# Embedding look-ups of a recommendation tower on one core: tables loaded whole, narrow first one-hots, transposes moved into the next look-up, a tenth table looked up by TensorE

## The chip, the cores and the metric

The kernel runs on one core of one Trainium2 chip. The metric is the device time of one execution in microseconds (us), as the median over repeated runs. Everything said of single instructions comes from one profiled execution.

## The reference

For 2048 samples, 26 embedding tables of 128 columns are looked up by integer ids; together with a dense vector these make 27 features per sample. All pairwise dot products of the 27 features and the dense vector go through three dense layers. All is float32.

```
e = stack([tbl_0[ids[:, 0]], ..., tbl_25[ids[:, 25]]], axis=1)      # (2048, 26, 128)
all_emb = concatenate([r_bottom_output[:, None, :], e], axis=1)      # (2048, 27, 128)
z = einsum('bfd,bgd->bfg', all_emb, all_emb)[:, triu_i, triu_j]      # 351 pairs
h = concatenate([z, r_bottom_output], axis=1)                        # 479
h = maximum(h @ W_top1 + b_top1, 0); h = maximum(h @ W_top2 + b_top2, 0)
y = h @ W_top3                                                       # (2048, 1)
```

Nine tables have 1000 rows (0, 4, 7, 9, 16, 17, 20, 21, 25), eight have 1250 rows (6 is one of these), eight 12500 and one 125000.

## The kernel before

The batch is cut into 8 pairs of 256 samples, a pair into two tiles of 128 samples (tiles 0 to 15). Features reach the tile `eT` (column = sample, row = embedding dimension) on three ways.

Seventeen tables are **gathered** by POOL: one indirect DMA a table and tile into `e`, 17 a tile, 272 in all, two tiles deep. TensorE turns a group of 3 or 4 gathered blocks at a time (`transposes(t, g)`, five groups a tile) into a PSUM bank of a ring of three, and ACT copies the group into `eT` (`copy_groups`). POOL may gather tile t's group g once tile t-2's group g is transposed.

Nine small tables are **looked up by TensorE**: each is split into 8 chunks of 125 rows; VectorE (DVE) compares the broadcast ids with the row numbers and writes one-hot matrices `oh` (`one_hot`), and TensorE multiplies table chunk by one-hot, twice, for an upper and a lower part of the float32 table (`look_up`, the two matmuls of lines 278 and 280). The parts come from ACT (`upper_parts`, a cast) and DVE (`split`, a subtraction). A call of `look_up` works through a set of tables at once, and ACT then copies the sums from the PSUM tile `look` to `eT` (`copy_looked_up`). Pair 0 has the sets (2, 3 and 4 tables), the other pairs (5 and 4 tables). The one-hots stand in a ring of six slots, five tables wide. The tables themselves pass through a staging tile with three slots, so a load waits on SyncE's queue (SP) until the split of the table three before it is done.

The dense vector is copied by ACT (`copy_bottom`).

Then `grams(t)` makes the dot products of a tile, 128 small matmuls that the trace shows as 256 instructions, each into 32 of the 128 PSUM partitions; DVE moves them out (`pairs`), ACT packs them (`pack`), TensorE transposes them (`z_transposes`), and `layer1`, `layer2`, `layer3` follow, with ACT for the ReLUs and copies. `layer3` has one output column, so it writes one PSUM partition and 256 sample columns.

The order on each engine is written out by hand. On TensorE, after pair 0's look-ups and tile 0's grams come seven rounds, i = 0 to 6; round i handles the pair i+1 with tiles a = 2i+2 and b = 2i+3. It starts with the first set of look-ups of pair i+1, between whose chunks stand the grams of tile 2i+1; then layer 2 of pair i-1, transposes of a, layer 3 of pair i-1, the second set with the other transposes of a and the z transposes between the chunks, and at the end layer 1 of pair i with grams of a and transposes of b between its parts. In the rounds 0 to 5 the end reads:

```
layer1(i, 1, i, halves=[1])
grams(a, range(4, 6))
transposes(b, 2)
grams(a, [6])
transposes(b, 3)
grams(a, [7])
transposes(b, 4)
```

The list `ORDER` gives every PSUM bank of the ring its order of use.

Of the kernel before, what the change touches and what calls it, by code (L numbers as in the profile page):

```python
# [5 lines left out]
SMALL = [0, 4, 7, 9, 16, 17, 20, 21, 25]  # L6
CH = 125


def dlrm_tower(nc, bottom_t, ids, ids_small, tables, small, w1z, w1r, b1, w2, b2, w3, out):  # L10
# [7 lines left out]
    P = 128  # L18
    D, B = bottom_t.shape
    NT, NS = len(tables), len(small)  # L20
    F = 1 + NT + NS
# [5 lines left out]
    GROUPS = len(GROUP)  # L27
    SG = P // FP
# [8 lines left out]
    CMAX = NC[0]  # L37
    assert all(n == CMAX for n in NC)
    SETS = [[(0, 1), (2, 3, 4), (5, 6, 7, 8)]] + [[(0, 1, 2, 3, 4), (5, 6, 7, 8)]] * (PAIRS - 1)

    EARLY = {s: 1 - len(s) % 2 if s[0] else 0 for sets in SETS for s in sets}
    SW = max(len(s) for sets in SETS for s in sets)
    NSLOT = 6
    NIDS = 2
    STAGE = 8
    NST = 3
# [4 lines left out]
    PIECES = [(j, c, min(STAGE, NC[j] - c)) for j in range(NS) for c in range(0, NC[j], STAGE)]  # L51

    def pieces_to(j):
        return sum(p[0] <= j for p in PIECES)


    SEQ = [(i, s) for i in range(PAIRS) for s in range(len(SETS[i]))]
    LEN = [max(NC[j] for j in SETS[i][s]) for i, s in SEQ]

# [8 lines left out]

    def banks(i, s):
        return (len(SETS[i][s]) + 1) // 2  # L70
# [6 lines left out]
    ORDER = [("t", t, g) for t in range(2) for g in range(GROUPS)]  # L77
    for i in range(LP):
        a, b = 2 * i + 2, 2 * i + 3
        ORDER += [("h2", i - 1)] * (i > 0) + [("t", a, 0), ("t", a, 1)] + [("y", i - 1)] * (i > 0)  # L80
        ORDER += [("z", 2 * i), ("t", a, 2), ("t", a, 3), ("z", 2 * i + 1), ("t", a, 4), ("h1", i, 0)]
        ORDER += [("t", b, 0), ("h1", i, 1), ("t", b, 1)]
        if i < LP - 1:
            ORDER += [("t", b, g) for g in range(2, GROUPS)]
# [5 lines left out]
    with ctx:  # L90
# [12 lines left out]
        shared = sb("shared", [P, NST * STAGE * D], fp32)  # L103
        stage = shared[0:CH].rearrange("p (n c d) -> p n c d", n=NST, c=STAGE)
# [4 lines left out]
        ids_b = sb("ids_b", [P, NIDS, SW, NP], i32)  # L109
        oh = sb("oh", [CH, NSLOT, SW, NP + 8], fp32r)  # L110
        z = sb("z", [P, 2, FP * F], fp32)
        zc = sb("zc", [P, 2, F * O2], fp32)
        zT = sb("zT", [KP, KT, NP], fp32)
        w1zs = sb("w1zs", [KP, KT, N1], fp32)
        w1rs = sb("w1rs", [D, N1], fp32)
        w3s = sb("w3s", [P, C2], fp32)
        b1s = sb("b1s", [P, C1], fp32)
        b2s = sb("b2s", [P, C2], fp32)
        ends = [0, C1 * NP, (C1 + C2) * NP, (C1 + C2) * NP + C1 * N2, (C1 + C2 + 2) * NP + C1 * N2]
        assert ends[4] <= NST * STAGE * D  # L120
        h1 = shared[:, 0:ends[1]].rearrange("p (c b) -> p c b", c=C1)
        h2 = shared[:, ends[1]:ends[2]].rearrange("p (c b) -> p c b", c=C2)
        w2s = shared[:, ends[2]:ends[3]].rearrange("p (c n) -> p c n", c=C1)
        y = shared[0:1, ends[3]:ends[4]].rearrange("p (k b) -> p k b", k=2)
# [11 lines left out]
        s_ids = [sem(f"small_ids_loaded{n}") for n in range(NIDS)]  # L136
        s_tab = [sem(f"piece_loaded{n}") for n in range(NST)]
        s_upper = sem("upper_parts")
        s_split = sem("pieces_split")
# [32 lines left out]

        flatT = eT[:].rearrange("p k b f -> p (k b) f")
# [4 lines left out]
        def _(sp):  # L178
            def load_ids(i, s):
                n = number(i, s)  # L180
                w = len(SETS[i][s]) + EARLY[SETS[i][s]]
                if n >= NIDS:
                    sp.wait_ge(s_oh, chunks_to(*SEQ[n - NIDS]))
                j = SETS[i][s][0] - EARLY[SETS[i][s]]
                src = ids_small[i:i + 1, j:j + w, :].to_broadcast([P, w, NP])
                sp.dma_start(ids_b[:, n % NIDS, 0:w, :], src).then_inc(s_ids[n % NIDS], 16)

            def load_piece(n):
                j, c, m = PIECES[n]
                if n >= NST:  # L190
                    sp.wait_ge(s_split, n - NST + 1)
                src = small[j].rearrange("(p c) d -> p c d", p=CH)[:, c:c + m, :]
                sp.dma_start(stage[0:112, n % NST, 0:m], src[0:112]).then_inc(s_tab[n % NST], 16)
                sp.dma_start(stage[112:CH, n % NST, 0:m], src[112:CH]).then_inc(s_tab[n % NST], 16)
# [6 lines left out]
            def store(n, at, samples):  # L201
                sp.wait_ge(s_yc, n + 1)
                sp.dma_start(out[at:at + samples, :].rearrange("b o -> o b"),
                             y[:, n % 2, 0:samples]).then_inc(s_out[n % 2], 16)
# [3 lines left out]
            load_piece(0)  # L208
            load_piece(1)
            load_bottom(0)  # L210
            load_ids(0, 1)
            load_piece(2)
            load_piece(3)
            load_piece(4)
            load_ids(0, 2)
            for n in range(5, len(PIECES)):
                load_piece(n)
            sp.dma_start(w1zs[:], w1z.rearrange("m p n -> p m n")).then_inc(s_w, 16)
            sp.dma_start(w1rs[:], w1r).then_inc(s_w, 16)
            sp.wait_ge(s_split, len(PIECES))  # L220
            sp.dma_start(w2s[:], w2.rearrange("(c p) n -> p c n", p=P)).then_inc(s_w, 16)
            with nc.allow_non_contiguous_dma(reason="small vectors"):
                sp.dma_start(w3s[:], w3.rearrange("(c p) o -> p (c o)", p=P)).then_inc(s_w, 16)
                sp.dma_start(b1s[:], b1.rearrange("(c p) -> p c", p=P)).then_inc(s_w, 16)
                sp.dma_start(b2s[:], b2.rearrange("(c p) -> p c", p=P)).then_inc(s_w, 16)
            for i in range(1, PAIRS):
                load_ids(i, 0)
                load_bottom(i)
# [10 lines left out]
        def _(pool):  # L239
# [4 lines left out]
            nc.gpsimd.iota(row_of_i[:], pattern=[[1, CMAX]], base=0, channel_multiplier=CMAX).then_inc(s_iota, 1)  # L244
            pool.wait_ge(s_idx, 16)
            for t in range(TILES):
                for g in range(GROUPS):
                    if t >= 2:
                        pool.wait_ge(s_tr, GROUPS * (t - 2) + g + 1)
                    for s in range(GROUP[g][0], sum(GROUP[g])):  # L250
# [6 lines left out]
        def _(pe):  # L257
# [7 lines left out]
            def look_up(i, s, chunks=None):  # L265
# [3 lines left out]
                for c in chunks or range(LEN[n]):  # L269
                    if c == 0 and n:  # L270
                        pe.wait_ge(s_lc, banks_to(*SEQ[n - 1]))
                    if c == 0 and i == 0:
                        pe.wait_ge(s_split, pieces_to(js[-1]))
                    pe.wait_ge(s_oh, first + c + 1)
                    for a, j in enumerate(js):
                        dst = look[:, a // 2, (a % 2) * NP:(a % 2 + 1) * NP]
                        rows = oh[:, (first + c) % NSLOT, EARLY[js] + a, 0:NP]
                        nc.tensor.matmul(dst, upper[:, BASE[j] + c, :], rows, start=c == 0 and a % 2 == 0,  # L278
                                         stop=False, skip_group_check=True)
                        last = nc.tensor.matmul(dst, lower[:, BASE[j] + c, :], rows, start=False,  # L280
# [3 lines left out]
            def transposes(t, g):  # L284
                pe.wait_ge(s_g[t % 2][g], 16 * GROUP[g][1] * (t // 2 + 1))
                dst = take(("t", t, g))
                at, count = GROUP[g]
# [54 lines left out]
            def layer3(n, samples=slice(0, NP)):  # L342
                dst = take(("y", n))
                pe.wait_ge(s_h2c, n + 1)
                for c in range(C2):
                    last = nc.tensor.matmul(dst[0:1, samples], w3s[:, c:c + 1], h2[:, c, samples],  # L346
                                            start=c == 0, stop=c == C2 - 1)
# [339 lines left out]
```

## Time and profile before

| | |
|---|---|
| runs | 378.73, 379.03 and 380.1 us, median 379.03 |
| profiled execution | 378.7 us, of which the span of the instructions is 376.9 us |
| TensorE (PE) busy | 339.3 us, 90% of the span |
| POOL busy | 262.4 us, 70% |
| DVE busy | 229.0 us, 61% |
| ACT busy | 123.9 us, 33% |
| DMA | 36.54 MB, mean 97 GB/s |

PE is matmuls, PEld the loads of their stationary operand, which overlap them. Matmul ends are modelled, so a matmul's price is best read from the distance of starts. The granted clock is a share of 2.4 GHz: 1.00 is that level, 0.50 is 1.2 GHz. The time is the span and 1.8 us around it.

### The profile page before, as it was taken

To read this page: it belongs to the slowest core of one execution; us is meant where nothing else is said; L and a number is where in the kernel's file an instruction comes from. 1 tells how busy PE (TensorE), PEld (TensorE's weight loads), DVE (VectorE), ACT (ScalarE), POOL (GpSimd) and SP (SyncE) were. 2 spreads that over 40 slices of the span, in tenths; PEclk is the share of its full clock that TensorE was granted. 3 is DMA by queue.
4 is the path that set the end of the run, shared out by engine and by line. 5 is a ranking of instruction groups with operands and counts; after the bars stand their busy time and mean duration, and the time that the engine had idled before them with its cause. 6 is when DMAs were issued, how large, how long until landed. Compare 5 with 4: busy or idle time off the path is not lost.

```text
span 376.9 us, 13094 instructions
## 1 busy us (share of the span) xinstructions
PE 339.3 (90%) x6036; PEld 301.0 (80%) x6036; DVE 229.0 (61%) x163; ACT 123.9 (33%) x233; POOL 262.4 (70%) x279
## 2 busy tenths in 40 slices
PE   0645688999899999999999999999999999999986
PEld 0545678898788978898898988898998888897775
DVE  1767996995476818775576919575674938620120
ACT  2244032154305431343314430533324430543332
POOL 5878777777777777777777777777777777776000
PEclk9968599999999999999999999999999999999999
DMA  7995942422413232232424142232424142212000
GB/s 187 249 258 159 260 132 56 125 58 51 143 53 91 85 106 87 57 123 56 142 53 124 52 138 57 56 122 57 143 52 125 52 142 53 58 49 59 2 4 2
DMA packets 16042, 36.54 MB, mean 97 GB/s; under 512 B 6156, under 2 KB 7829, under 8 KB 15988
## 3 DMA queue, kind: packets, MB, share of 16 engines
q0 software_dynamic: 8704, 17.84, 18.2%
q1 hardware_dynamic: 7284, 17.86, 15.4%
q8 instruction: 48, 0.79, 0.9%
q14 instruction: 6, 0.05, 0.0%
HBM read 35.67 MB, written 0.01 MB: 95 GB/s over the span
## 4 chain that ended last, share of the span: by engine, by line
PE 83%; DVE 6%; ACT 4%; DMA 3%; issue 2%; SPq 1%; ACTq 0%
PE look L278 20%; PE look L280 17%; PE gram L305 13%; PE ring L327 11%; PE ring L338 8%; PE ring L289 7%; DVE oh L599 5%; PE ring L325 5%; DMA shared<-table 3%; PE ring L346 2%; ACT shared L513 2%; PE ring L314 1%; DVE lower L606 1%; ACT eT L468 1%; ACT upper L527 1%
## 5 line engine op out<-in xcount | busy, mean ns | idle before, releaser
L251 POOL DMA_INDIRECT e<-table,idx x272 | 261.6, 962 | 84.1 <-issue 79.5
L599 DVE TENSOR_SCALAR oh<-ids_b,row_of 125x1280 fp32r<-125x1280 int32 (+2 forms) x136 | 188.9, 1441 | 30.8 <-PE look L280 23.0
L278 PE MATMUL look<-oh,upper 125*128 125x256 f32 x576 | 155.7, 305 | 27.0 <-DVE oh L599 26.1
L280 PE MATMUL look<-oh,lower 125*128 125x256 f32 x576 | 146.0, 288 | 0.0
L278 PEld LDWEIGHTS look<-oh,upper 125*128 125x128 f32 x576 | 113.0, 196 | 32.5 <-issue 28.7
L280 PEld LDWEIGHTS look<-oh,lower 125*128 125x128 f32 x576 | 113.2, 197 | 0.0
L613 DVE STREAM_TRANSPOSE z<-gram 128x864 f32<-128x864 f32 x16 | 30.9, 1934 | 87.6 <-PE gram L305 87.6
L481 ACT COPY eT<-ring 128x384 f32<-128x384 f32 (+1 forms) x80 | 46.7, 605 | 47.2 <-PE ring L289 47.2
L305 PEld LDWEIGHTS gram<-eT 128*32 128x32 f32 x4096 | 45.4, 110 | 19.7 <-issue 11.6
L305 PE MATMUL gram<-eT 128*32 128x27 f32 x4096 | 56.4, 195 | 3.0 <-issue 2.5
L327 PE MATMUL ring<-zT,w1zs 126*128 126x256 f32 (+1 forms) x216 | 47.5, 355 | 0.0
L289 PE MATMUL ring<-ident,e 128*128 128x128 f32 x272 | 42.1, 277 | 1.4 <-ACT eT L481 1.0
L327 PEld LDWEIGHTS ring<-zT,w1zs 126*128 126x128 f32 x216 | 37.8, 190 | 4.5
L468 ACT COPY eT<-look 128x512 f32<-128x512 f32 (+1 forms) x40 | 25.0, 710 | 31.4 <-PE look L280 31.3
L289 PEld LDWEIGHTS ring<-ident,e 128*128 128x128 f32 x272 | 31.3, 141 | 4.6 <-issue 1.8
L474 ACT COPY eT<-bT 128x256 f32<-128x256 f32 x8 | 5.4, 674 | 75.9 <-PE gram L305 75.9
L338 PE MATMUL ring<-shared 128*128 128x256 f32 (+1 forms) x144 | 29.4, 357 | 1.0 <-ACT shared L504 0.9
L338 PEld LDWEIGHTS ring<-shared 128*128 128x128 f32 x144 | 24.5, 190 | 3.8 <-issue 1.2
L504 ACT ACTIVATE shared<-ring,b1s 128x256 f32<-128x256 f32 (+1 forms) x36 | 14.2, 446 | 33.2 <-PE ring L327 33.2
L325 PE MATMUL ring<-bT,w1rs 128*128 128x256 f32 (+1 forms) x72 | 21.7, 383 | 0.6 <-ACT zT L496 0.6
L606 DVE TENSOR_TENSOR lower<-shared,upper 125x1024 fp32r<-125x1024 f32 x9 | 10.8, 1223 | 15.9 <-ACT upper L527 15.9
L527 ACT CAST upper<-shared 125x1024 fp32r<-125x1024 f32 x9 | 9.3, 1048 | 17.3 <-DMA shared<-table 17.3
(19 smaller groups left out, 64.9 us busy)
## 6 DMA issues: line engine op xcount, KB each, us to landing
ids_b<-ids_small SPq DMA_DIRECT2D x15, 640.0 KB
e<-table,idx POOLq DMA_INDIRECT x272
shared<-table SPq DMA_DIRECT2D x9, 448.0 KB
bT<-bottom_t SPq DMA_DIRECT2D x8, 128.0 KB
w1zs<-w1z SPq DMA_DIRECT2D x1, 756.0 KB
shared<-w SPq DMA_DIRECT2D x1, 512.0 KB
shared<-table SPq DMA_DIRECT2D x9, 52.0 KB
ids_b<-ids_small SPq DMA_DIRECT2D x1, 384.0 KB
```

The lines of the kernel that those rows point to most:

```text
L251: nc.gpsimd.indirect_dma_start(out=e[:, t % 2, s, :], out_offset=None, in_=tables[s], in_offset=bass.IndirectOffsetOnAxis(ap=idx[:, t, s:s ...
L278: nc.tensor.matmul(dst, upper[:, BASE[j] + c, :], rows, start=c == 0 and a % 2 == 0, stop=False, skip_group_check=True)
L280: last = nc.tensor.matmul(dst, lower[:, BASE[j] + c, :], rows, start=False, stop=c == NC[j] - 1, skip_group_check=True)
L289: last = nc.tensor.transpose(dst[:, n * P:(n + 1) * P], e[:, t % 2, at + n, :], ident[:])
L305: last = nc.tensor.matmul(gram[FP * s:FP * (s + 1), u, n * F:(n + 1) * F], v, v[:, 0:F], start=True, stop=True, skip_group_check=True)
L325: nc.tensor.matmul(o, w1rs[:, c * P:(c + 1) * P], bT[:, i % 2, samples], start=True, stop=False)
L327: last = nc.tensor.matmul(o, w1zs[:, m, c * P:(c + 1) * P], zT[:, m, samples], start=False, stop=m == KT - 1)
L338: last = nc.tensor.matmul(o, w2s[:, c, v * P:(v + 1) * P], h1[:, c, samples], start=c == 0, stop=c == C1 - 1)
L468: copy(flatT[:, :, f:f + n], src).then_inc(s_lc, 1)
L481: copy(eT[:, t % 2, :, 1 + at:1 + at + count], src).then_inc(s_tc, 1)
L599: nc.vector.tensor_scalar(oh[:, at % NSLOT, w, 0:NP], ids_b[0:CH, n % NIDS, w, :], row_of[:, c:c + 1], None, ALU.is_equal).then_inc(s_oh, 1)
L613: nc.vector.transpose(z[:, t % 2, :].rearrange("p (u n g) -> p g u n", u=2, g=F), gram[:, :, 0:Q // 2 * F].rearrange("p u (n g) -> p g u n ...
```

## The change

**Start.** The staging tile becomes `shared`, wide enough for nine whole tables, so SP issues all of their loads one behind the other without a wait; ids are loaded for each set. Buffers of later stages (`w1zs`, `w1rs`, `zT`, `zc`, `z`, beside `h1`, `h2`, `w2s`, `y`) now lie in `shared` as well, and the weight loads wait for the nine splits. Pair 0's nine tables become five sets of 2, 2, 2, 2 and 1, each with a one-hot ring of eight slots three tables wide, and the sets take turns in the three banks of `look`. ACT and DVE get a new written order. From pair 1 on the one-hot ring has five slots in place of six.

**Transposes.** The groups 3 and 4 of each odd tile leave the end of a round (and pair 0's end) and stand between the first chunks of the next round's first look-up; grams are cut in pieces of 64 instructions throughout.

**Tenth table.** Table 6 (1250 rows, 10 chunks) is also loaded and split, in round 0, and looked up by TensorE in pairs 2 to 7 (`TEN`), in the first set, whose last two chunks hold this table alone; the sets are then 5 and 5. In these pairs POOL gathers 16 tables a tile and group 4 has two blocks.

**Layer 3.** `w3` is padded to 32 columns, and the 256 samples are cut in four parts of 64, each written to its own 32 partitions; copy and store of `y` follow.

```
-SMALL = [0, 4, 7, 9, 16, 17, 20, 21, 25]
+SMALL = [6, 0, 4, 7, 9, 16, 17, 20, 21, 25]
+TEN = [2, 3, 4, 5, 6, 7]
+    def rows(t, g):
+        return GROUP[g][1] - (g == GROUPS - 1 and t // 2 in TEN)
-    SETS = [[(0, 1), (2, 3, 4), (5, 6, 7, 8)]] + [[(0, 1, 2, 3, 4), (5, 6, 7, 8)]] * (PAIRS - 1)
+    SETS = [[(1, 2), (3, 4), (5, 6), (7, 8), (9,)]]
+    SETS += [[(0, 1, 2, 3, 4), (5, 6, 7, 8, 9)] if i in TEN else [(1, 2, 3, 4, 5), (6, 7, 8, 9)] for i in range(1, PAIRS)]
+    BANK0 = [[0, 1, 2, 0, 1]] + [[0, 0]] * (PAIRS - 1)
-    NSLOT = 6
+    SW, SW0 = 5, 3
+    NSLOT, NSLOT0 = 5, 8
...
             sp.dma_start(idx[:], ids).then_inc(s_idx, 16)
             load_ids(0, 0)
+            load_table(1)
+            load_table(2)
+            load_ids(0, 1)
+            load_table(3)
+            load_table(4)
...
+            load_ids(0, 4)
+            load_table(9)
             load_bottom(0)
+            load_ids(1, 0)
+            load_bottom(1)
+            sp.wait_ge(s_split, WHEN[5] + 1)
+            load_table(0)
+            sp.wait_ge(s_split, NS - 1)
...
 PE, look_up:
+                    if c == 0 and (i or s >= 3):
+                        pe.wait_ge(s_lc, banks_to(*SEQ[n - 1 if i else s - 3]))
+                    if c == 0 and (i == 0 or js[0] == 0):
+                        pe.wait_ge(s_split, WHEN[js[-1] if i == 0 else 0] + 1)
...
 PE, layer3:
-                    last = nc.tensor.matmul(dst[0:1, samples], w3s[:, c:c + 1], h2[:, c, samples],
-                                            start=c == 0, stop=c == C2 - 1)
+                    for s in range(SG):
+                        part = slice(samples.start + s * count, samples.start + (s + 1) * count)
+                        last = nc.tensor.matmul(dst[FP * s:FP * (s + 1), 0:count], w3s[:, c, :], h2[:, c, part],
+                                                start=c == 0, stop=c == C2 - 1, skip_group_check=True)
...
 PE, order:
             look_up(0, 1)
             transposes(0, 1)
+            look_up(0, 2)
             transposes(0, 2)
-            look_up(0, 2)
+            look_up(0, 3)
             transposes(0, 3)
             transposes(0, 4)
+            look_up(0, 4)
             transposes(1, 0)
+            grams(0)
             transposes(1, 1)
-            grams(0)
-            for g in range(2, GROUPS):
-                transposes(1, g)
+            transposes(1, 2)
 each round:
                 look_up(i + 1, 0, range(0, 2))
-                grams(2 * i + 1, range(0, 2))
+                transposes(a - 1, 3)
                 look_up(i + 1, 0, [2])
-                grams(2 * i + 1, [2])
+                transposes(a - 1, 4)
                 look_up(i + 1, 0, [3])
-                grams(2 * i + 1, [3])
+                grams(a - 1, range(0, 2))
...
-                    grams(a, [6])
-                    transposes(b, 3)
-                    grams(a, [7])
-                    transposes(b, 4)
+                    grams(a, range(6, 8))
...
 ACT, order of the start:
+            upper_part(1)
+            upper_part(2)
+            upper_part(3)
+            copy_looked_up(0, 0)
+            upper_part(4)
+            copy_groups(0, [0])
+            upper_part(5)
+            copy_looked_up(0, 1)
+            upper_part(6)
+            copy_groups(0, [1])
+            upper_part(7)
+            copy_looked_up(0, 2)
+            copy_groups(0, [2])
+            upper_part(8)
+            copy_looked_up(0, 3)
+            copy_groups(0, [3, 4])
+            upper_part(9)
+            copy_bottom(0)
+            copy_looked_up(0, 4)
```

## Rows read from the trace of the kernel before

**Rows 1.** Page, part 2: busy tenths and granted clock in 40 slices of 9.4 us.

```profile
PE   0645688999899999999999999999999999999986
PEclk9968599999999999999999999999999999999999
```

**Rows 2.** Windows: us, busy PE, PEld, DVE, ACT, POOL, then clock, DMA share, GB/s.

```profile
25.30:28.80 3.50, 3.46 (x16) 3.49 (x17) 3.50 (x5) 1.75 (x2) 2.68 (x3) 0.50 1.03 263
...
40.90:46.00 5.10, 5.04 (x24) 5.07 (x25) 5.10 (x4) 0.00 (x0) 3.88 (x5) 0.50 0.89 265
...
60.50:340.00 279.50, 275.62 (x4931) 244.94 (x4930) 184.77 (x122) 94.90 (x181) 211.34 (x224) 1.00 0.30 86
```

**Rows 3.** Windows of half a microsecond, PE alone: busy, clock, DMA share, GB/s.

```profile
20.00:20.50 0.50, 0.18 (x2) 1.00 0.89 358
...
22.00:22.50 0.50, 0.00 (x0) 0.56 0.95 381
```

**Rows 4.** Timeline of DVE and ACT in the start: start, duration, instruction, [idle before].

```profile
11.37 1.22 DVE L606 TENSOR_TENSOR lower<-shared,upper 125x1024 fp32r<-125x1024 f32 x1 [0.82 <-ACT upper L527]
12.52 2.46 DVE L599 TENSOR_SCALAR oh<-ids_b,row_of 125x512 fp32r<-125x512 int32 x6
...
39.28 17.53 DVE L599 TENSOR_SCALAR oh<-ids_b,row_of 125x1280 fp32r<-125x1280 int32 x12
...
19.77 0.59 ACT L468 COPY eT<-look 128x512 f32<-128x512 f32 x1 [2.48 <-PE look L280]
20.83 2.00 ACT L527 CAST upper<-shared 125x1024 fp32r<-125x1024 f32 x2
...
38.01 0.47 ACT L481 COPY eT<-ring 128x384 f32<-128x384 f32 x1
```

**Rows 5.** Timeline of PE at the end of pair 0.

```profile
54.86 2.87 PE L305 MATMUL gram<-eT 128*32 128x27 f32 x178
58.51 1.11 PE L305 MATMUL gram<-eT 128*32 128x27 f32 x78 [0.78 <-issue]
59.56 1.20 PE L289 MATMUL ring<-ident,e 128*128 128x128 f32 x9
60.52 0.36 PE L278 MATMUL look<-oh,upper 125*128 125x256 f32 x1
```

**Rows 6.** Timeline of PE in the rounds: look-ups, transposes, grams, layers 1 and 3.

```profile
87.18 0.60 PE L289 MATMUL ring<-ident,e 128*128 128x128 f32 x4
...
211.97 0.59 PE L325 MATMUL ring<-bT,w1rs 128*128 128x256 f32 x2
...
224.90 0.28 PE L278 MATMUL look<-oh,upper 125*128 125x256 f32 x1
225.02 0.28 PE L280 MATMUL look<-oh,lower 125*128 125x256 f32 x1
...
236.47 0.96 PE L305 MATMUL gram<-eT 128*32 128x27 f32 x64
237.36 0.39 PE L278 MATMUL look<-oh,upper 125*128 125x256 f32 x1
...
243.35 1.02 PE L346 MATMUL ring<-shared,w3s 128*1 128x256 f32 x4 [0.21 <-ACT shared L513]
244.30 0.38 PE L278 MATMUL look<-oh,upper 125*128 125x256 f32 x1
...
247.57 0.49 PE L289 MATMUL ring<-ident,e 128*128 128x128 f32 x3
247.82 0.37 PE L278 MATMUL look<-oh,upper 125*128 125x256 f32 x1
...
253.65 0.60 PE L325 MATMUL ring<-bT,w1rs 128*128 128x256 f32 x2
```

**Rows 7.** Timeline of POOL: the slowest gather and the last one.

```profile
31.75 2.97 POOL L251 DMA_INDIRECT e<-table,idx  x1 [0.30 <-issue]
...
346.33 0.95 POOL L251 DMA_INDIRECT e<-table,idx  x1 [0.31 <-issue]
```

More of the change, by code:

```diff
@@ L20, in dlrm_tower @@
     NT, NS = len(tables), len(small)
-    F = 1 + NT + NS
+    F = NT + NS
     FP = 32
@@ L27, in dlrm_tower, with rows_to @@
     GROUPS = len(GROUP)
+    def rows(t, g):
+        return GROUP[g][1] - (g == GROUPS - 1 and t // 2 in TEN)
+    def rows_to(t, g):
+        return sum(rows(u, g) for u in range(t % 2, t + 1, 2))
     SG = P // FP
@@ L67, in chunks_to, with slot, used_before @@
         return sum(LEN[:number(i, s) + 1])
+    def slot(at):
+        return SW0 * (at % NSLOT0) if at < FIRST else SW * ((at - FIRST) % NSLOT)
+    def used_before(at):
+        if at < FIRST + NSLOT and at >= FIRST:
+            return min(FIRST, FIRST - NSLOT0 + (slot(at) + SW - 1) // SW0 + 1)
+        return max(0, at + 1 - (NSLOT0 if at < FIRST else NSLOT))
     def banks(i, s):
@@ L249, in _ @@
                         pool.wait_ge(s_tr, GROUPS * (t - 2) + g + 1)
-                    for s in range(GROUP[g][0], sum(GROUP[g])):
+                    for s in range(GROUP[g][0], GROUP[g][0] + rows(t, g)):
                         nc.gpsimd.indirect_dma_start(
@@ L269, in look_up @@
                 for c in chunks or range(LEN[n]):
[L270 to L273, printed above, removed]
+                    if c == 0 and (i or s >= 3):
+                        pe.wait_ge(s_lc, banks_to(*SEQ[n - 1 if i else s - 3]))
+                    if c == 0 and (i == 0 or js[0] == 0):
+                        pe.wait_ge(s_split, WHEN[js[-1] if i == 0 else 0] + 1)
                     pe.wait_ge(s_oh, first + c + 1)
                     for a, j in enumerate(js):
-                        dst = look[:, a // 2, (a % 2) * NP:(a % 2 + 1) * NP]
-                        rows = oh[:, (first + c) % NSLOT, EARLY[js] + a, 0:NP]
-                        nc.tensor.matmul(dst, upper[:, BASE[j] + c, :], rows, start=c == 0 and a % 2 == 0,
+                        if c >= NC[j]:
+                            continue
+                        dst = look[:, BANK0[i][s] + a // 2, (a % 2) * NP:(a % 2 + 1) * NP]
+                        ones = oh[:, slot(first + c) + EARLY[i][s] + a, 0:NP]
+                        nc.tensor.matmul(dst, upper[:, BASE[j] + c, :], ones, start=c == 0 and a % 2 == 0,
                                          stop=False, skip_group_check=True)
-                        last = nc.tensor.matmul(dst, lower[:, BASE[j] + c, :], rows, start=False,
+                        last = nc.tensor.matmul(dst, lower[:, BASE[j] + c, :], ones, start=False,
                                                 stop=c == NC[j] - 1, skip_group_check=True)
@@ L520, in copy_y, with upper_part @@
                 act.wait_ge(s_yp, n + 1)
-                copy(y[:, n % 2, 0:samples.stop - samples.start], bank(("y", n))[0:1, samples]).then_inc(s_yc, 1)
-            def upper_parts(first, end):
-                for n in range(first, end):
-                    j, c, m = PIECES[n]
-                    act.wait_ge(s_tab[n % NST], 32 * (n // NST + 1))
-                    copy(upper[:, BASE[j] + c:BASE[j] + c + m], stage[:, n % NST, 0:m]).then_inc(s_upper, 1)
-            upper_parts(0, 3)
-            copy_bottom(0)
-            copy_looked_up(0, 0)
-            copy_groups(0, [0])
-            upper_parts(3, 7)
-            copy_looked_up(0, 1)
-            copy_groups(0, [1])
-            upper_parts(7, len(PIECES))
-            copy_groups(0, [2])
-            copy_looked_up(0, 2)
-            copy_groups(0, [3, 4])
-            copy_groups(1)
+                count = (samples.stop - samples.start) // SG
+                copy(y[:, n % 2, 0:count], bank(("y", n))[:, 0:count]).then_inc(s_yc, 1)
+            def upper_part(j):
+                act.wait_ge(s_tab[j], 64 if NC[j] > K0 else 32)
+                copy(upper[:, BASE[j]:BASE[j + 1]], whole[j]).then_inc(s_upper, 1)
+            upper_part(1)
[15 more added lines that the diff above has]
+            upper_part(9)
+            copy_bottom(0)
+            copy_looked_up(0, 4)
+            copy_groups(1, [0])
+            copy_groups(1, [1, 2])
             for i in range(LP):
                 a, b = 2 * i + 2, 2 * i + 3
+                copy_groups(a - 1, [3])
                 pack(2 * i)
+                copy_groups(a - 1, [4])
+                if i == 0:
+                    upper_part(0)
                 copy_bottom(i + 1)
@@ L682 @@
     out = nc.dram_tensor("out", (B, 1), mybir.dt.float32, kind="ExternalOutput").ap()
-    dlrm_tower(nc, ap["bottom_t"], ap["ids"], ap["ids_small"], [ap[f"table{t}"] for t in gathered],
+    dlrm_tower(nc, ap["bottom_t"], ap["ids"], ap["ids_small"], [ap[f"table{t}"] for t in gathered + SMALL[:1]],
                [ap[f"table{t}"] for t in SMALL], ap["w1z"], ap["w1r"], ap["b1"], ap["w2"], ap["b2"], ap["w3"], out)
```

206 lines of the change are left out of this document (107 added, 99 removed).

## The prediction, made before the changed kernel was run

> **What bounds the kernel now.** I read the page's forty slices first: TensorE is busy in nine tenths or more of nearly every slice after the seventh, and only the first six have gaps [rows 1]. The windows say it sharper: from 60.5 to 340 us TensorE is busy 275.6 of 279.5 us at the full clock [rows 2]. So a saving elsewhere in the rounds is worth nothing, each instruction added to TensorE there costs its full price, and 3.9 us is all the idle time left. The start is the other stage: the first look-up of pair 1 stands at 60.52 us [rows 5], and TensorE waits there for tables, one-hots and copies. POOL is the runner-up. A gather takes 0.95 + 0.30 = 1.25 us, 34 of them a pair are 42.4 us, and the last one is issued at 346.3 us [rows 7], while TensorE's own round takes 41.7 us, from one layer 1 at 211.97 to the next at 253.65 us [rows 6]. It stays hidden because POOL may run two tiles ahead.
>
> The sum is therefore: how much sooner TensorE reaches the rounds, plus what is added to and taken from TensorE inside them.
>
> **The start.** Before, a table waited on SP for a staging slot. Nine whole tables are 4.6 MB, the ids 1.2 MB, the gathers 64 KB every 1.25 us or 51 GB/s; at the 263 GB/s of a loaded window [rows 2] some 210 GB/s are left for SP's loads, so the ninth table lands at about 3 + 5.9 MB / 210 GB/s = 31 us. The work that hides this transfer is the chain below, which asks for that table at about 42 us. The narrow one-hots cost 2.46 / 6 = 0.41 us a chunk against 17.53 / 12 = 1.46 us at five tables [rows 4], so they too leave the path: a chunk of a set of two is four matmuls, 0.48 us at the full clock.
>
> What remains is a chain that the new order of ACT makes. Set s may start when its second table is split; that table's cast stands on ACT behind the copy of set s-1's sums, and this copy waits for the end of set s-1. Each gap is thus: wake-up 0.2, copy 0.59, cast 1.0, subtraction 1.22, wake-up 0.1 = 3.1 us [rows 4]. The third gap has one group copy of 0.47 more, the fourth two (3.6 and 4.0 us). Only the transposes of pair 0, about 0.5 us, lie under each gap.
>
> A set of two tables is 32 matmuls. At the full clock matmuls start 0.119 us apart [rows 6], so 3.8 us. At half clock 16 took 3.5 us and 24 took 5.1 us [rows 2], 0.21 us each, after which the clock rose. Cold for those stretches a set is 5.3 to 6.05 us. Which holds? TensorE's last matmul ended near 20.2 us and the granted clock fell near 22.2 us, about 2.1 us later [rows 3], and so it went at the second of the two long gaps; the new gaps leave TensorE idle 2.6 to 3.5 us, a little longer. I take 4.9 us for each of sets 1, 2 and 3, and 2.6 us for the last (16 matmuls, 1.9 to 3.4 us).
>
> From the split that ends at 11.37 + 1.22 = 12.6 us [rows 4], which a set of two tables needs in both kernels: set 0 cold, 6.05; gaps 3.1 + 3.1 + 3.6 + 4.0 = 13.8; sets 14.7 + 2.6; the last copy 0.9; tile 0's grams 4.0 (they took 4.7 us with their stall, and four pieces at 0.69 us would be 2.8 [rows 5, 6]; the same long run of small instructions stands there again, so nearer the upper end); two groups of transposes 0.85. That is 55.5 us against 60.5: **-5.0 us**. Best case 3.8, 1.9 and 2.8: 50.3 us (-10.2). Worst case 6.05, 3.4 and 4.7: 60.4 (-0.1).
>
> **Transposes and gram pieces.** The two groups that leave the start are made in round 0: a group of three inside a look-up takes 0.33 us there (0.25 for the slot, and the next matmul starts 0.08 late) [rows 6]: **+0.7 us**. In the other rounds they only move. Their copies are wanted by the grams after chunk 3; the second is ready about half a microsecond before, since it has the pack of the tile before ahead of it on ACT. Cutting grams in fewer pieces saves changes between small and full matmuls. A piece of 64 costs 1.1 us inside look-ups, two of 32 cost 1.14, and at the round's end some 0.1 us goes. I take 0.15 us a round for six rounds, **-0.9 us** (0 to -1.8). POOL waits for the moved transposes two tiles later, with slack since it has less to do. If half a microsecond on ACT does not suffice, it costs its lack seven times.
>
> **Tenth table.** Twenty matmuls more a pair at 0.119 us, 2.38 us, less two transposes at 0.11 us: 2.16 us a pair, six pairs, **+12.9 us**. Nothing covers it: TensorE has no idle time there. ACT's third copy of the sums lies under layer 1. DVE gains two narrow one-hots of some 0.25 us a pair. The load, cast and split of the table itself lie in round 0 beside 38 us of TensorE work. Bounds: the 3.9 us of idle time of all rounds could at most absorb that much, and with nothing absorbed it is 12.9.
>
> What it relieves is POOL, 12 gathers or 15 us. In the kernel before, POOL's lateness costs nothing yet. With a start 5 us earlier it would just about begin to, so the relief is worth far less than its price.
>
> **Layer 3.** Four instructions hold a slot of 0.95 us [rows 6]. After, there are sixteen with a quarter of the columns, in four strips of the array. If the two passes of one strip follow each other and the strips do not overlap, the stream is 16 x 64 columns, as long as before. The nearest row is the gram piece: 64 instructions of 27 columns, in strips also, in 0.69 us, and 0.9 us up to the next look-up [rows 6], so entering and leaving costs about 0.2 us each. At 0.027 us a pass of 64 columns (a quarter of the 0.22 us of 256, halved for overlap as in the grams) 16 are 0.43 us, with both changes 0.65 to 0.8: I take -0.3 us for each of seven pairs and -0.3 at the tail, **-2.4 us** (0 to -4.4).
>
> The Trainium skill bears on this place. "TensorEngine Tiling (Array Packing)", under Key Properties, says that a change of the tiling mode drains TensorE. The trace agrees in that the first look-up after a gram piece is late; by the page alone the layer's gain would go in two drains and the sum would be 2.4 us higher.
>
> **Sum.** -5.0 + 0.7 - 0.9 + 12.9 - 2.4 = +5.3 us. The profiled execution took 378.7 us, 0.3 under the median of the runs; so 378.7 + 5.3 = **384.0 us**.
>
> **Rivals.**
>
> *The clock stays up* in the gaps of the start, as 2.6 us of idle time is little more than 2.1. Sets take 3.8 and 1.9 us: 3.3 + 0.7 = 4.0 us sooner, **380.0 us**. Against it: both falls of the trace came before 2.6 us of idle time. Chance 0.24. The skill's "TensorE: Matmul & The Clock Gate", section "Why this matters for your kernels", would have this one, as it asks only that no long idle gap lie between bursts; by it the sum is the 380.0 just worked out.
>
> *The one-hot ring of five slots sets the pace.* DVE needs 16 x 1.46 + 2 x 0.25 + some 4 for the two calls of `pairs` = 27.9 us of a round of 43.4 us, but in bursts, and with five slots it stands one chunk (1.2 us of matmuls) less ahead when the second set begins. A stall of one one-hot a round: 7 x 0.7 = 5 us, **389 us**. Against it: five are ready before the first set, and between the sets TensorE has 5.5 us of layers and transposes. Chance 0.13.
>
> *Gathers come late.* With nine tables queued at once more gathers are issued slowly, as the one of 2.97 us was [rows 7]. Counted back from the last, gather 55, the last of tile 3's first group, ends at 346.3 + 0.95 - 217 x 1.25 = 76 us, and I estimate two more to land. TensorE used it at 87.18 us, 26.7 us into the rounds [rows 6], and would now at 82.2, 4 us after it lands; 6 us of delay cost 2: **386 us**. Later pairs have slack. Chance 0.10.
>
> *Faster.* The one mechanism big enough is a shorter chain in the start: if the casts and splits ran ahead of need, gaps of 3.1 to 4.0 us would shrink to ACT's copy and wake-up, 0.8 us, 10.6 us less in all: 384.0 - 10.6 = **373.4 us** by TensorE alone, though tile 3's gathers, there at 78 us, would hold a TensorE that comes at 71.6 us and give back some of it: **376.5 us** if half is given back. The change turns faster than before from a first look-up of pair 1 at 55.5 - 5.3 = 50.2 us. Against it: the order of ACT in the diff puts the casts behind the copies. Chance 0.10.
>
> *The forecast*: 0.40, itself 382 to 387. The remaining 0.03 is a start without any gain (389 us).
>
> **How the numbers follow.** All bounds at their best give 376 us, all at their worst 392. The range 378.5 to 389.5 holds the forecast, the clock rival, late gathers and most of the ring rival, and leaves out the faster one and the ends. What a measurement of this kernel can tell from no change is 0.5%, here 377.1 to 380.9 us. Faster 0.12: the faster case and the best edge of the clock rival. Same 0.22: the rest of the clock rival and the low edge of the forecast. Slower 0.66.
>
> **What would show it.** In the changed profile: the first look-up of pair 1 near 55.5 us (right if 53 to 58); five bursts of look-ups with gaps of 3.1 to 4.0 us that end in a subtraction; half clock in at least two of them; rounds of about 43.4 us from pair 2 on, against 41.7; layer 3 in a slot of 0.6 to 0.8 us; no wait of TensorE for gathers; POOL waiting for transposes. The prediction is wrong if the rounds are not longer (TensorE then had slack that I do not see), if DVE ends waits of TensorE in them (the ring), or if pair 1 starts before 50 us.

## The result, and the profile after

| | before | changed |
|---|---|---|
| median, us | 379.56 (378.73 to 380.1) | 385.4 (382.94 to 386.64) |
| ratio, with its 95% interval | | 1.0127 [1.0074, 1.018] |
| profiled execution, us | 378.7 (span 376.9) | 386.64 (span 384.8) |

The change makes the kernel slower by 1.3%, against a forecast of 384.0 us. The sum was nearly right, but two groups of its terms were off in opposite directions. The profiled execution is the slowest of the four, so its surplus (7.9 us) is above the medians' (5.8 us). Here and below a median is over all runs of a kernel, while a ratio leaves out the few runs in a slower state of the chip, which take some per cent longer.

The page's slices, against [rows 1], show the ragged part no shorter than before:

```profile
PE   0574658999999999999999999999999999999975
PEclk9989896999999999999999999999999999999999
```

The start went much as worked out up to tile 0's grams. The timeline of DVE and ACT answers to [rows 4]: the copy of a set's sums, the cast behind it, the subtraction behind that.

```profile
28.75 0.60 ACT L507 COPY eT<-look 128x512 f32<-128x512 f32 x1 [5.37 <-PE look L318]
29.25 1.05 ACT L565 CAST upper<-shared 125x1024 fp32r<-125x1024 f32 x1
...
30.33 1.23 DVE L656 TENSOR_TENSOR lower<-shared,upper 125x1024 fp32r<-125x1024 f32 x1 [0.26 <-ACT upper L565]
```

The next set starts 0.05 us after that, at 31.61 us; the gap from 28.56 is 3.05 us. (Of the third and fourth gap the timeline says "issue", but they too end 0.1 us after a subtraction of DVE.) TensorE's timeline has the four gaps and, after the fifth set, what no term of the sum had:

```profile
20.12 0.60 PE L327 MATMUL ring<-ident,e 128*128 128x128 f32 x4
23.18 0.58 PE L316 MATMUL look<-oh,upper 125*128 125x256 f32 x1 [2.46 <-DVE lower L656]
...
28.56 0.60 PE L327 MATMUL ring<-ident,e 128*128 128x128 f32 x4
31.61 0.39 PE L316 MATMUL look<-oh,upper 125*128 125x256 f32 x1 [2.45 <-DVE lower L656]
...
35.53 0.49 PE L327 MATMUL ring<-ident,e 128*128 128x128 f32 x3
39.01 0.36 PE L316 MATMUL look<-oh,upper 125*128 125x256 f32 x1 [2.99 <-issue]
...
44.41 0.82 PE L327 MATMUL ring<-ident,e 128*128 128x128 f32 x6
48.34 0.36 PE L316 MATMUL look<-oh,upper 125*128 125x256 f32 x1 [3.11 <-issue]
...
51.20 2.88 PE L343 MATMUL gram<-eT 128*32 128x27 f32 x181 [0.30 <-issue]
58.88 1.40 PE L343 MATMUL gram<-eT 128*32 128x27 f32 x75 [4.79 <-issue]
60.20 1.76 PE L327 MATMUL ring<-ident,e 128*128 128x128 f32 x7
61.61 0.56 PE L316 MATMUL look<-oh,upper 125*128 125x256 f32 x1
```

Grams that start 3.7 us sooner than in [rows 5] end later, because TensorE stands still for 4.8 us inside one uninterrupted run of them, waiting for nothing that the profile names. The windows of that stretch (us, busy PE, PEld, DVE, ACT, POOL, clock, DMA share, GB/s) show what is going on beside it:

```profile
52.00:54.00 2.00, 1.76 (x114) 1.45 (x114) 1.62 (x2) 0.00 (x0) 1.70 (x2) 1.00 1.00 326
54.00:56.00 2.00, 0.09 (x9) 0.00 (x0) 0.00 (x0) 0.00 (x0) 1.39 (x3) 1.00 1.09 280
56.00:58.00 2.00, 0.00 (x0) 0.00 (x0) 0.00 (x0) 0.00 (x0) 1.50 (x2) 0.81 1.03 363
58.00:60.00 2.00, 1.12 (x73) 1.10 (x73) 0.00 (x0) 0.00 (x0) 1.58 (x2) 0.50 0.39 118
```

The DMA engines are full from about 51 us on, TensorE stands from 54.1 to 58.9 us, and the stall ends soon after they empty; the clock has fallen to half meanwhile, and the transposes and the first look-ups behind the grams still run at it. The queues in the window from 50 to 60 us (packets, MB, share of 16 engines):

```profile
q1 hardware_dynamic: 2252, 2.19, 68.8%
q0 software_dynamic: 265, 0.57, 17.8%
q8 instruction: 1, 0.02, 0.8%
```

These 2.19 MB are the weights and the ids of pair 1's second set, which SP issues from 48.27 us on, once the ninth table is split. Before, the weights were issued from 33.6 us on. Queue 8 brings instructions by the same engines. By its size it is TensorE's: it has 49 packets and 0.80 MB in the whole execution, 64 bytes for each of TensorE's 12504 matmuls and weight loads, so a packet holds some 256 of them.

In the rounds TensorE is the bound, as before [rows 2, 6]:

```profile
61.60:340.00 278.40, 275.89 (x5057) 252.00 (x5056) 189.01 (x136) 94.98 (x182) 207.93 (x218) 1.00 0.30 85
```

A round, from one layer 1 to the next, and layer 3 in it:

```profile
217.63 1.46 PE L365 MATMUL ring<-shared 126*128 126x256 f32 x6
...
248.33 0.43 PE L387 MATMUL ring<-shared,w3s 128*32 128x64 f32 x16 [0.21 <-ACT shared L552]
248.69 0.39 PE L316 MATMUL look<-oh,upper 125*128 125x256 f32 x1
...
260.25 1.46 PE L365 MATMUL ring<-shared 126*128 126x256 f32 x6
```

That is 42.62 us against 41.7, and a slot of 0.36 us against 0.95. Nothing on this engine's list of waits names a gather or a one-hot.

### The profile page after: what moved, and what is told of

It is laid out like the page before. It is cut to its first block, busy times and chain, and to the rows that moved or that the text cites. A ratio compares the mean times of both kernels' runs of the same rounds, so it can differ in the third digit from the quotient of the medians.

```text
span 384.8 us, 13561 instructions
## 1 busy us (share of the span) xinstructions
PE 345.7 (90%) x6252; PEld 315.5 (82%) x6252; DVE 228.0 (59%) x192; ACT 126.2 (33%) x240; POOL 254.6 (66%) x268
## 4 chain that ended last, share of the span: by engine, by line
PE 88%; issue 4%; ACT 4%; DMA 2%; DVE 1%; SPq 1%; ACTq 0%
PE look L316 23%; PE look L318 20%; PE gram L343 13%; PE ring L365 11%; PE ring L376 7%; PE ring L327 6%; PE ring L363 5%; DMA shared<-table 2%; ACT shared L552 2%; PE ring L352 1%; PE ring L387 1%; DVE lower L656 1%; ACT eT L507 1%; ACT upper L565 1%; ACT shared L543 0%
## 5 line engine op out<-in xcount | busy, mean ns | idle before, releaser
L316 PE MATMUL look<-oh,upper 125*128 125x256 f32 x636 | 170.4, 303 | 25.3 <-DVE lower L656 18.4
L318 PE MATMUL look<-oh,lower 125*128 125x256 f32 x636 | 161.0, 288 | 0.0
L316 PEld LDWEIGHTS look<-oh,upper 125*128 125x128 f32 x636 | 124.9, 196 | 28.4 <-issue 20.2
L318 PEld LDWEIGHTS look<-oh,lower 125*128 125x128 f32 x636 | 125.0, 197 | 0.0
L663 DVE STREAM_TRANSPOSE shared<-gram 128x864 f32<-128x864 f32 x16 | 30.6, 1916 | 91.7 <-PE gram L343 91.7
L520 ACT COPY eT<-ring 128x384 f32<-128x384 f32 (+2 forms) x80 | 47.4, 608 | 77.4 <-PE ring L327 76.3
L365 PE MATMUL ring<-shared 126*128 126x256 f32 (+1 forms) x216 | 47.5, 355 | 0.0
L507 ACT COPY eT<-look 128x512 f32<-128x512 f32 (+1 forms) x46 | 27.8, 688 | 42.8 <-PE look L318 42.8
L365 PEld LDWEIGHTS ring<-shared 126*128 126x128 f32 x216 | 37.8, 190 | 4.5
L363 PE MATMUL ring<-bT,shared 128*128 128x256 f32 (+1 forms) x72 | 21.7, 383 | 0.6 <-ACT shared L535 0.6
L656 DVE TENSOR_TENSOR lower<-shared,upper 125x1024 fp32r<-125x1024 f32 (+1 forms) x10 | 12.5, 1246 | 4.9 <-ACT upper L565 4.9
```

The source lines that it names most:

```text
L316: nc.tensor.matmul(dst, upper[:, BASE[j] + c, :], ones, start=c == 0 and a % 2 == 0, stop=False, skip_group_check=True)
L318: last = nc.tensor.matmul(dst, lower[:, BASE[j] + c, :], ones, start=False, stop=c == NC[j] - 1, skip_group_check=True)
L363: nc.tensor.matmul(o, w1rs[:, c * P:(c + 1) * P], bT[:, i % 2, samples], start=True, stop=False)
L365: last = nc.tensor.matmul(o, w1zs[:, m, c * P:(c + 1) * P], zT[:, m, samples], start=False, stop=m == KT - 1)
L507: copy(flatT[:, :, f:f + n], src).then_inc(s_lc, 1)
L520: copy(eT[:, t % 2, :, 1 + at:1 + at + count], src).then_inc(s_tc, 1)
```

## The experiments

All times are medians; "before" was run beside each, so kernels are best compared by their ratios to it.

| kernel | us | ratio to before, 95% interval |
|---|---|---|
| changed kernel | 385.4 | 1.0127 [1.0074, 1.018] |
| weights late | 381.6 | 1.0032 [0.9994, 1.007] |
| weights early | 379.0 | 0.995 [0.9917, 0.9983] |
| layer 3 in one row | 386.9 | 1.0172 [1.0108, 1.0235] |
| no tenth table | 375.8 | 0.9881 [0.9825, 0.9938] |
| grams in smaller pieces | 383.3 | 1.0083 [1.0053, 1.0114] |
| weights early, tenth table in two pairs | 371.5 | 0.9769 [0.9727, 0.981] |
| weights early, tenth table in one pair | 374.0 | 0.9848 [0.9815, 0.9881] |
| weights early, casts ahead | 379.8 | 0.9984 [0.995, 1.0018] |
| two pairs and filled gaps | 371.1 | 0.9736 [0.9692, 0.978] |
| kernel before with strips | 379.3 | 0.9981 [0.9943, 1.0019] |
| two pairs and casts ahead | 372.9 | 0.9791 [0.9746, 0.9836] |

**What the stall is: weights late and weights early.**

```
 weights late:
             load_table(0)
-            sp.wait_ge(s_split, NS - 1)
+            load_ids(1, 1)
+            sp.wait_ge(s_gram, 1)
...
-                load_ids(i, 1)
                 if i >= 2:
+                    load_ids(i, 1)
 weights early:
-            sp.wait_ge(s_split, NS - 1)
+            sp.wait_ge(s_split, WHEN[6] + 1)
```

> The changed kernel, but the six weight loads wait until tile 0's grams are done, and the ids of pair 1's second set are loaded ahead of them. Theory: TensorE's stall of 4.8 us inside tile 0's grams is the fetch of its instructions held up behind 2.2 MB of weights and ids that start to load at 48.3 us. Then the grams take 4 to 5 us instead of 9.1, the first look-up of pair 1 stands near 56 us instead of 61.6, and the time falls by about 5 to 380.5 us. Rival: the stall comes with any long run of small instructions, whatever the DMA does; then the grams still take 9 us and the time stays at 385.

> The changed kernel, but the six weight loads wait only for the sixth table in order to be split (about 31 us) instead of the ninth (48 us), so they land in a stretch in which the DMA queues are nearly empty. Theory of the held fetch: no stall in tile 0's grams beyond about 1 us, first look-up of pair 1 near 56 us, 380.5 us. Rival, a stall that belongs to the run of small instructions: 385. A third possibility, that loads of 2.2 MB at 32 us hold back the ids of pair 1 or gathers: a new wait of DVE for ids and no gain.

Weights late gave 381.6 us, weights early 379.0 us, 3.8 and 6.4 us below the changed kernel, where both were expected at about 380.5. Timeline of TensorE, first with the weights late, then early:

```profile
49.51 2.67 PE L344 MATMUL gram<-eT 128*32 128x27 f32 x181
53.27 1.10 PE L344 MATMUL gram<-eT 128*32 128x27 f32 x75 [1.10 <-issue]
54.30 0.99 PE L328 MATMUL ring<-ident,e 128*128 128x128 f32 x7
```

```profile
50.52 2.68 PE L343 MATMUL gram<-eT 128*32 128x27 f32 x181
54.75 0.84 PE L343 MATMUL gram<-eT 128*32 128x27 f32 x75 [1.55 <-issue]
```

The stall stays in its place, after the same 181 recorded matmuls, and shrinks to 1.1 and 1.6 us; the grams take 4.8 and 5.0 us instead of 9.1. So a pause belongs to the run of small instructions, and its length changes with the transfers beside it. In the window of 50 to 60 us the early kernel's queues read (against 2252, 265 and 1 packets above):

```profile
q0 software_dynamic: 281, 0.58, 23.2%
q8 instruction: 2, 0.03, 1.7%
q1 hardware_dynamic: 59, 0.06, 1.6%
```

Is it the fetch of instructions that waits? Asked for windows of 0.1 us, the traces place the packet of queue 8 that belongs to the pause. Here it is for the changed kernel (56.1 to 56.2 us), then for the kernel before (56.2 to 56.3):

```profile
q8 instruction: 1, 0.02, 82.1%
```

```profile
q8 instruction: 1, 0.02, 60.8%
```

| us | grams begin | packet begins | TensorE goes on | pause |
|---|---|---|---|---|
| kernel before | 54.9 | 56.2 | 58.5 | 0.8 |
| weights late | 49.5 | 50.9 | 53.3 | 1.1 |
| weights early | 50.5 | 52.1 | 54.8 | 1.6 |
| filled gaps (below) | 46.4 | 49.6 | 52.1 | 2.5 |
| changed kernel | 51.2 | 56.1 | 58.9 | 4.8 |
| no tenth table (below) | 50.7 | 56.8 | 59.3 | 5.7 |

TensorE always goes on 2.2 to 2.8 us after this packet begins, in these and in the other traces, and the later the packet begins after the grams, the longer is the pause. So TensorE waits there for its instructions to be fetched. Why it begins late is not shown directly; that it waits behind the loads in the engines fits, as with the loads of weights moved it begins 1.4 to 3.3 us after the grams, and with them in place 4.5 to 6.1. Full engines alone do not settle the length: in "casts ahead" (below) the DMA share is 0.89 from 44 to 50 us, and the pause is 1.5 us.

The Trainium skill, "Runtime: NRT & Kernel Launch", section "Instruction fetch mechanics", says that each sequencer fetches its instructions in blocks by its own DMA queue and calls the cost "mostly hidden". The trace agrees on the blocks and the queue; in this place the cost was 4.8 us and it was not hidden.

**What the tenth table costs, and what it buys: no pair, two pairs, one pair.**

```
 no tenth table (the changed kernel):   TEN = []
 two pairs (with weights early):        TEN = [2, 3]
 one pair (with weights early):         TEN = [2]
```

> The changed kernel with the tenth table looked up in no pair (TEN empty): 17 tables gathered everywhere; the table is still loaded and split. Theory: TensorE is the bound in the rounds, so 12.9 us go and TensorE alone would end at 372.5 us; the gathers then bind, 272 of 1.25 us from 3.2 us on with about 5 us lost at the start, so the last lands near 350 us and the end is 24 us later, 375 to 377. Rival: the relief of POOL was needed and pays for itself: 385 or more.

> Weights early as before, and the tenth table looked up in pairs 2 and 3 only. TensorE: 379.0 less four pairs at 2.1 us is 370.5. Gathers: 268 of them, of which the last lands near 345 us, and the end is 24 us later: 371 us. So 370.5 to 372 if TensorE and the gathers are the two bounds. Rival, that the relief of POOL pays in later pairs too: no better than 375.

> Weights early, the tenth table in pair 2 only. TensorE alone would end at 368.4, the gathers (270) hold it at 350 + 24 less 1 = 373 us. Theory of two bounds: 371 to 373, not better than with two pairs, and TensorE waits for gathers near the end. If only TensorE bound: 368.4.

375.8, 371.5 and 374.0 us: the first two landed inside what was expected, and one pair came 1 us above its range of 371 to 373. Between six pairs (379.0) and two (371.5), both with early weights, a pair costs 7.5 / 4 = 1.9 us by the medians. In the traces, rounds with the table take 42.6 us (four of them in the kernel with early weights, 126.55 to 296.78 us) and those without 40.0 (170.90 to 331.03 us in the kernel with two pairs), 2.5 us. With one pair the other bound shows in TensorE's list of waits, and with no pair it has just appeared in spite of the long stall at the start (engine line waited for: us in total, times, longest):

```profile
PE ring L327 <- DMA e<-table,idx: 3.2, 4, 1.7
```

```profile
PE ring L327 <- DMA e<-table,idx: 0.4, 1, 0.4
```

The first line is one pair, the second no pair. The kernel with two pairs has no such wait. Of the amounts tried it is the balance of the two engines, 2.3% below the kernel before.

**Can the start be shorter: casts ahead.** ACT casts and DVE splits the tables of a set before the copy of the set before it.

```
             upper_part(3)
+            upper_part(4)
             copy_looked_up(0, 0)
-            upper_part(4)
             copy_groups(0, [0])
             upper_part(5)
+            upper_part(6)
             copy_looked_up(0, 1)
-            upper_part(6)
... and so on for 7 to 9, and the same on DVE
```

> Weights early, six pairs with the tenth table, and ACT's casts and DVE's splits of the start placed one table ahead of need, so that a set of look-ups no longer waits for the copy of the set before. This is the mechanism of the prediction's faster rival. The gaps of 3.1 to 4.0 us should shrink until the landing of the tables binds, the ninth at about 33 us, and the first look-up of pair 1 comes at 44 to 48 us instead of 56. If TensorE were then alone the time would fall by 8 to 12 us to 369; but the gathers of tile 3 land between 80 and 96 us and hold TensorE: then it waits for them by as much as it gained, and the time is 376 to 378. The trace tells the two apart by the wait of transposes for gathers.

> Casts ahead and early weights, tenth table in pairs 2 and 3 only. TensorE reaches the rounds at 51 us in place of 56 to 59, but the gathers hold tile 3 as before, and the last gather near 345 us sets the end: 369.5 to 371, so no more than 2 us under the kernel with two pairs and the old order of casts (371.5). If TensorE alone were the bound: 366.

379.8 us with six pairs (379.0 with the old order) and 372.9 with two (371.5). With six pairs 376 to 378 us was expected and the rounds' first look-up at 44 to 48 us. TensorE's timeline has it at 51.1 us instead of the 56.3 of weights early. TensorE stands for gathers once before tile 0's grams and five more times up to 96 us:

```profile
43.91 0.80 PE L327 MATMUL ring<-ident,e 128*128 128x128 f32 x4 [2.55 <-DMA e<-table,idx]
...
75.80 0.55 PE L327 MATMUL ring<-ident,e 128*128 128x128 f32 x3 [0.97 <-DMA e<-table,idx]
...
95.87 0.55 PE L327 MATMUL ring<-ident,e 128*128 128x128 f32 x3 [1.55 <-DMA e<-table,idx]
```

The sum of these waits is 6.9 us, of which 4.4 fall into the rounds, against the 5.2 us that the start gained. For two pairs 369.5 to 371 us was expected and 372.9 measured, with 7.8 us of such waits. The gathers take back about the whole gain of the start, more than I had expected.

**What the clock in the gaps costs: filled gaps.** Matmuls of the identity go to a free bank between the first sets; nothing reads them.

```
             look_up(0, 0)
             transposes(0, 0)
+            fill(1, 11)
             look_up(0, 1)
             transposes(0, 1)
+            fill(2, 11)
... 13 before look_up(0, 3) and 13 before look_up(0, 4)
```

> The kernel with early weights and two pairs (371.5 us), with 11, 11, 13 and 13 matmuls of the identity (about 0.22 us each) into a free PSUM bank in the four gaps between the first look-ups, so that TensorE is idle there for less than half a microsecond. Nothing reads them. If the gaps cost clock, the granted clock stays at full from about 19 us on, a set of two tables takes 3.8 us each time, and the first look-up of pair 1 comes 1.5 to 4 us sooner; of that the gathers (last one near 345 us) let through 1 us at most: 370 to 371.5. If the clock of the start does not matter, or the fill delays the sets by itself: 371.5 to 373.

371.1 us, the same as without the fill (371.5). TensorE's timeline, the transposes that end sets 0 to 3, first with filled gaps, then without:

```profile
18.30 0.60 PE L327 MATMUL ring<-ident,e 128*128 128x128 f32 x4
...
25.27 0.60 PE L327 MATMUL ring<-ident,e 128*128 128x128 f32 x4
...
32.24 0.49 PE L327 MATMUL ring<-ident,e 128*128 128x128 f32 x3
...
39.61 0.82 PE L327 MATMUL ring<-ident,e 128*128 128x128 f32 x6
```

```profile
19.66 0.60 PE L327 MATMUL ring<-ident,e 128*128 128x128 f32 x4
...
27.93 0.60 PE L327 MATMUL ring<-ident,e 128*128 128x128 f32 x4
...
36.41 0.49 PE L327 MATMUL ring<-ident,e 128*128 128x128 f32 x3
...
45.06 0.82 PE L327 MATMUL ring<-ident,e 128*128 128x128 f32 x6
```

A set and its gap take 7.0, 7.0 and 7.4 us instead of 8.3, 8.5 and 8.7, 4.1 us less in three. That is the clock's price in the start, for this pair of executions, and the first look-up of pair 1 comes 4.8 us sooner (54.3 against 59.1), more than the 1.5 to 4 expected. It did not reach the end: the rounds of this execution without the table take 40.8 us (256.91 to 297.72) against 40.0, though their instructions are the same, and the grams of tile 0 have a pause of 2.5 us.

**Layer 3 and the pieces of grams.**

```
 one row (the changed kernel):
-  matmul(dst[FP * s:FP * (s + 1), 0:count], w3s[:, c, :], h2[:, c, part], ...)    # for s in range(SG)
+  matmul(dst[0:1, samples], w3s[:, c, 0:1], h2[:, c, samples], ...)
 strips: the same, turned round, in the kernel before
 smaller pieces (the changed kernel):
-  grams(a - 1, range(2, 4)), range(4, 6), range(6, 8) after chunks 4, 5, 6
+  grams(a - 1, [2]), [3], [4], range(5, 8) after chunks 4, 5, 6, 7
```

> The changed kernel with layer 3 as it was before: one output row, 256 columns, four instructions. The slot in the trace went from 0.95 to 0.36 us. If the slot is the whole price, seven pairs give 4.1 us and the two half batches at the end 0.4: 389.9 us. If entering and leaving the strips costs as the prediction had it, 2.4 us: 387.8. If layer 3 is hidden, no change from 385.4.

> The kernel before with the new layer 3 alone (four strips, padded w3, store from four partitions). TensorE gives back 7 x 0.6 + 0.4 = 4.6 us, so 375.1 us if TensorE alone is the bound. The last gather is issued at 346.3 us and lands some 2 us later, and TensorE used it at 353.5, so up to 4 us can be taken before the gathers bind: 375.3 to 375.8, with a first wait of transposes for gathers near the end. If the strips gain only what the prediction had: 377.3.

> The changed kernel with the grams inside the first look-up cut in five pieces of 64, 32, 32, 32 and 96 instructions instead of four of 64, all else kept. In the trace a change between look-ups and grams seems to cost about 0.2 us on top of the instructions, so one piece more a round is 7 x 0.2 = 1.4 us and the round grows from 42.62 to about 42.8: 386.5 us. If the pieces' price is the prediction's (0.04 us a pair of pieces), no change: 385.4. If the cut costs more than 3 us, the pieces are the main thing that the rounds gained.

One row: ratio 1.0172 against 1.0127, some 1.7 us, where 4 were expected; the intervals overlap and are too wide to rule out either nothing or 4. Strips in the kernel before: 379.3 against 380.4 us, 1.1 us with an interval that holds zero, where 4.6 were expected.

The traces give more. With one row four rounds take 43.4 us on average (128.57 to 302.00) against 42.8 (132.21 to 303.24), and in the kernel before the strips shorten rounds from 41.6 to 41.0 us (173.27 to 337.13). From the first look-up of pair 1 to the end the strips save 3.8 us in the changed kernel (323.2 for 327.0) and 2.6 us in the kernel before (313.8 for 316.4). So the slot's price is there in the rounds, and the starts of these executions hide it: the one with one row reached pair 1 at 57.3 us, 4.3 us sooner than the changed kernel's, and the kernel before with strips reached it at 62.1 us instead of 60.5, with a pause of 1.3 us in the grams and half clock behind it. The runs with strips in the kernel before also have a lower mean granted clock, 0.964 to 0.977 against 0.973 to 0.986 beside them. Whether the strips cause that or it is chance stays open.

Smaller pieces: 383.3 us, 2.1 us under the changed kernel where 1.1 more was expected, with rounds of 42.7 us, so the number of pieces inside the look-up is not what the rounds gained.

## Why the prediction was right, and where it was not

*The sign and the size.* +5.3 us were forecast and +5.8 us measured. That they lie so close is in part luck: in the profiled executions the start came out 6.1 us worse than forecast and the rest 3.5 us better. The main term, 12.9 us of look-ups that nothing covers, was sound: taking the tenth table out returns 9.6 us (385.4 to 375.8) before the gathers bind, and a pair costs 1.9 us by the medians and 2.5 by the rounds, of which 2.15 are look-ups less transposes (table below), against the 2.16 worked out.

*The chain of the start.* The gaps came out at 3.1, 3.1, 3.5 and 3.9 us from the timeline (3.1, 3.1, 3.6, 4.0 worked out). Sets 1 to 3 took 5.4, 3.9 and 5.4 us, the fourth 2.0: 16.7 in all against 17.3. Two of the three ran partly at half clock, so forecast and clock rival were each right for some of the gaps. Tile 0's grams begin at 51.2 us; the prediction's terms give 50.6. To meet it so closely was luck as well. In the five traces whose order is the same up to these grams (changed kernel, weights late, one row, no tenth table, smaller pieces), two, one, one, two and none of the sets 1 to 3 ran partly at half clock, and the grams begin between 47.3 and 51.2 us. Which gap costs the clock thus changes from one execution to the next; the four runs of the changed kernel, 382.9 to 386.6 us, differ by as much.

*The step that failed* is "tile 0's grams 4.0". They took 9.1 us, and the transposes behind them 1.3 at half clock instead of 0.85. The start became 1.1 us longer (61.6 against 60.5 us) and not 5.0 shorter. I had the row with the small pause in it [rows 5] and took it for a property of the run of instructions alone. That it is a wait for the fetch of instructions, by engines that the weights fill, is what I had missed. I put no price on the weights' new place, between the ninth split and the grams; it costs 6.4 us, as weights early shows.

*The rounds* made up for it. From the first look-up of pair 1 to the end it is 323.2 us against 316.4, +6.8 instead of +10.3. Added up from TensorE's timelines, by the distances of starts, a round is made of:

| us | before, from 253.65 | changed, from 217.20 | two pairs, round without the table, from 250.41 |
|---|---|---|---|
| look-ups | 18.83 | 20.98 | 18.63 |
| grams | 6.31 | 6.29 | 5.87 |
| transposes | 4.71 | 4.22 | 4.42 |
| layers 1 and 2 | 10.77 | 10.77 | 10.76 |
| layer 3 | 0.95 | 0.36 | 0.36 |
| round | 41.57 | 42.62 | 40.04 |

The terms "-2.4" for layer 3 and "-0.9" for transposes and pieces were too small. The slot of layer 3 shrank by 0.6 us and not by 0.3. The transposes fell by 0.49 us where the two that went are worth 0.22, and twenty matmuls more cost 2.15 us of look-ups and not 2.38, so moving transposes and cutting fewer pieces gave some 0.5 us a round and not 0.15. "TensorEngine Tiling (Array Packing)" of the Trainium skill, section "Key Properties", says that a change of mode drains TensorE, from which the prediction had worked out that the gain could go. The traces show no such price at layer 3: the first look-up behind the strips takes 0.39 us and behind the single row 0.38, and the whole slot is 0.36 us. Rounds of the same instructions differ by 0.8 us between kernels (40.0 and 40.8 above), of which 0.5 lie in the grams; why is open.

*The bounds.* "All bounds at their best give 376" leaves out the 3.9 us that idle time could absorb of the tenth table; with them it is 372. The range does not hang on it.

*The rivals.* The ring of five slots never set the pace: no wait of TensorE in the rounds ends in a one-hot. Late gathers did not occur in the changed kernel, which reaches pair 1 only at 61.6 us; with the weights moved it is reached at 55.0 and 56.3 us, and they appeared (1.0 and 0.5 us). The faster rival was built: pair 1 was reached at 51.1 us, and the gathers took back about all of the gain, where the prediction had let half through.

## What to carry to other kernels

Ask of every transfer that a change moves not only who waits for it but what else uses the DMA engines where it lands; a long run of small instructions on TensorE is a user too, as its instructions come by the same engines, though no semaphore says so. Where an engine stands and the profile names no releaser, look for the packets of the instruction queue beside the pause. When two engines are near each other's pace, work moved from one to the other is worth trying in several amounts: here six pairs lose 1.3%, and with the weights early two pairs win 2.3% and one pair 1.5%. A gain in the start counts only up to the next bound, and the trace of before can tell where that is, by counting back from the last gather.

## What was not expected of the hardware

A pause of TensorE with no releaser grew from 0.8 us [rows 5] to 4.8 us when 2.2 MB were loading beside it, and was 4.5 to 5.7 us in other kernels with the same loads there; with those loads elsewhere it was 1.0 to 2.5 us. It ended 2.2 to 2.8 us after the start of a 16 KB packet of the instruction queue. The count of instructions does not give it away: the same 256 take 4.7 to 9.8 us. Sixteen instructions of 32 output and 64 moving columns in four strips hold 0.36 us, less than half of the four instructions that they replace.
